# Attention scores from two float32r parts of q and k, in four strips of 32 rows

## The edit

q and k are split into two float32r parts in place of three bfloat16 parts. The four products of parts over 8 elements fill 32 rows, and each of the four heads of a group has its own 32 of the 128 rows, in the operand from memory as in the one held in the array; no rows are zero. The low part is made after the transpose (one copy and one subtraction of 512 columns) in place of three rounds on VectorE and ScalarE before it. A stack is loaded by 13 DMAs in place of 5. Stack 0 is loaded at step 18 in place of 26 in iterations 2 to 5, at 23 in place of 27 in iteration 1, and the uses of the lent bank that prepare q and k are moved earlier.

```diff
@@ -43,9 +43,8 @@
 GB = H // HG
-NPART = 3
-SROWS = NPART * NPART * DH
-KROWS = P
+NPART = 2
+KH = NPART * NPART * DH
 VA = DH + 1
@@ -126,20 +125,20 @@
     Stage(0, 1, logits=(6, 10, 12), late=20),
-    Stage(1, 2, qkv=((1, (2, 3, 4, 5, 6), (12, 14, 15)), (2, (11, 13, 15, 16, 18), (24, 25, 26))), late=27),
-    Stage(2, 6, qkv=((2, (2, 4, 6, 10, 13), (19, 21, 24)),), wo=((-2, 28, 30),), ffn=FK, late=26),
+    Stage(1, 2, qkv=((1, (2, 3, 4, 5, 6), (11, 12)), (2, (10, 13, 14, 15, 16), (21, 22))), late=23),
+    Stage(2, 6, qkv=((2, (2, 3, 4, 6, 9), (15, 17)),), wo=((-2, 28, 30),), ffn=FK, late=18),
     Stage(6, 7, wo=((-2, 28, 30),), ffn=FK_LAST, late=24),
...
-SPLIT_ACT = {1: "squares", 3: "roots", 5: "first", 7: "second"}
-SPLIT_DVE = {2: ("sums",), 4: ("time",), 6: ("rest",), 8: ("last",)}
-
-SPLIT_ALONE = {1: ("squares", "sums"), 2: ("roots",), 4: ("time", "first"), 5: ("rest",), 6: ("second",), 7: ("last",)}
+SPLIT_ACT = {1: "squares", 3: "roots"}
+SPLIT_DVE = {2: ("sums",), 4: ("time",)}
+
+SPLIT_ALONE = {1: ("squares", "sums"), 2: ("roots",), 4: ("time",)}
 HEAD_HB = 2
...
 HEAD_USES = ([u for hb in range(HEAD_HB) for u in [("vT", hb, 0)] + [("qkv", hb, j) for j in range(HJ)]]
-             + [("part", hb, t) for hb in range(HEAD_HB) for t in range(NPART)])
+             + [("part", hb, w) for hb in range(HEAD_HB) for w in range(2)])
 RANK_AT = 17
@@ -158,7 +157,7 @@
-    qk_d = nc.dram_tensor("qk_parts", (2, B, GB, NPART, DH * HG, S), BF16, kind="Internal").ap()
+    qk_d = nc.dram_tensor("qk_parts", (2, B, H, NPART, DH, S), F32, kind="Internal").ap()
     v_d = nc.dram_tensor("v_aug", (B, GB, P, JT, HG * VA), F32, kind="Internal").ap()
@@ -202,12 +200,11 @@
         rest = sb("rest", [P, HJ, 2 * D])
-        qss = sb("qss", [P, 2 * HJ * GB, HG])
-        parts = sb("parts", [P, NPART, HJ, 2 * D], BF16)
-        partT = sb("partT", [P, NPART, 2, HJ * P], BF16)
+        qss = sb("qss", [P, 2 * HJ * H])
+        partT = sb("partT", [P, NPART, 2, HJ * P], F32R)
         vbuf = sb("vbuf", [P, GB, HJ, HG * VA])
-        qst = [sb(f"qst{k}", [KROWS, HG, S], BF16) for k in range(2)]
-        kst = [sb(f"kst{k}", [KROWS, HG, S], BF16) for k in range(2)]
+        qst = [sb(f"qst{k}", [P, S], F32R) for k in range(2)]
+        kst = [sb(f"kst{k}", [P, S], F32R) for k in range(2)]
         vst = [sb(f"vst{k}", [P, JT, HG * VA]) for k in range(2)]
@@ -313,23 +310,23 @@
-            def store_part(b, half, t, src=partT):
-
-                dst = qk_d.rearrange("w b g t n (a s) -> w b t a g n s", a=2)
-                for w in range(2):
-                    sp.dma_start(dst[w, b, t, half], src[:, t, w, :]).then_inc(s["part_stored"], 16)
+            def store_part(b, half, w, src=partT):
+
+                dst = qk_d.rearrange("w b h t c (a s) -> w b t a h c s", a=2)
+                for t in range(NPART):
+                    sp.dma_start(dst[w, b, t, half], src[:, t, w, :].bitcast(F32)).then_inc(s["part_stored"], 16)
...
-                k_rows = qk_d.rearrange("w b g t n s -> w (b g) (t n) s").rearrange("w g (tc h) s -> w g tc (h s)", h=HG)
-                q_rows = qk_d.rearrange("w b g t (c h) s -> w (b g) t c (h s)", h=HG)
-                sp.dma_start(kst[par][0:SROWS].rearrange("r h s -> r (h s)"),
-                             k_rows[1, bass.ds(g, 1)].to_broadcast((NPART, NPART * DH, HG * S))
-                             ).then_inc(stack_loaded[par], 16)
-                for r in range(NPART):
-                    rows = slice(NPART * DH * r, NPART * DH * (r + 1))
-                    sp.dma_start(qst[par][rows].rearrange("r h s -> r (h s)"),
-                                 q_rows[0, g, r:r + 1].to_broadcast((NPART, DH, HG * S))
+                q_rows = qk_d.rearrange("w b (g h) t c s -> w (b g) h (t c) s", h=HG)
+                k_rows = qk_d.rearrange("w b (g h) t c s -> w (b g) (h t) c s", h=HG)
+                for i in range(HG * NPART):
+                    rows = slice(NPART * DH * i, NPART * DH * (i + 1))
+                    sp.dma_start(kst[par][rows].bitcast(F32), k_rows[1, g, i:i + 1].to_broadcast((NPART, DH, S))
+                                 ).then_inc(stack_loaded[par], 16)
+                for h in range(HG):
+                    rows = slice(KH * h, KH * (h + 1))
+                    sp.dma_start(qst[par][rows].bitcast(F32), q_rows[0, g, h:h + 1].to_broadcast((NPART, NPART * DH, S))
                                  ).then_inc(stack_loaded[par], 16)
@@ -492,18 +483,11 @@
                     A(rest[:], qk[:], ACT.Square).then_inc(s["qksq_ready"], 1)
-                elif part == "roots":
+                else:
                     act.wait_ge(s["qkss_ready"], hb + 1)
                     A(qss[:], qss[:], ACT.Sqrt, bias=1.0 + EPS).then_inc(s["q0_ready"], 1)
-                elif part == "first":
-                    act.wait_ge(s["comp0"], affine(hb, 2, 2))
-                    A(parts[:, 0], qk[:], ACT.Copy).then_inc(s["p0_ready"], 1)
-                else:
-                    act.wait_ge(s["rest_ready"], hb + 1)
-                    A(parts[:, 1], rest[:], ACT.Copy).then_inc(s["p1_ready"], 1)
-
-            for part, hb in (("squares", 0), ("roots", 0), ("first", 0), ("squares", 1), ("second", 0), ("roots", 1),
-                             ("first", 1), ("second", 1)):
+
+            for part, hb in (("squares", 0), ("roots", 0), ("squares", 1), ("roots", 1)):
                 if part == "squares":
@@ -690,40 +674,31 @@
-            tq = qss[:].rearrange("p (j w g) h -> p j w g h", j=HJ, w=2)
+            tq = qss[:].rearrange("p (j w n) -> p j w n", j=HJ, w=2)
             def split(part, hb, qk=qk, rest=rest):
-                wgc = qk[:].rearrange("p j (w g c h) -> p j w g c h", w=2, g=GB, c=DH)
-                sums = rest[:].rearrange("p j n -> p (j n)").rearrange("p (n c h) -> p n h c", c=DH, h=HG)[:, :, :, 1:]
+                heads = qk[:].rearrange("p j (w n c) -> p j w n c", w=2, c=DH)
+                sums = rest[:].rearrange("p j n -> p (j n)").rearrange("p (n c) -> p n c", c=DH)[:, :, 1:]
                 if part == "squares":
...
                 elif part == "roots":
-                    q_and_k = qss[:].rearrange("p n h -> p (n h)")
                     dve.wait_ge(s["qkss_ready"], hb + 1)
-                    root(q_and_k, q_and_k, root_tmp, 1.0 + EPS).then_inc(s["q0_ready"], 1)
-                elif part == "first":
-                    dve.wait_ge(s["comp0"], affine(hb, 2, 2))
-                    V.tensor_copy(parts[:, 0], qk[:]).then_inc(s["p0_ready"], 1)
-                elif part == "second":
-                    dve.wait_ge(s["rest_ready"], hb + 1)
-                    V.tensor_copy(parts[:, 1], rest[:]).then_inc(s["p1_ready"], 1)
+                    root(qss[:], qss[:], root_tmp, 1.0 + EPS).then_inc(s["q0_ready"], 1)
                 elif part == "sums":
...
                     V.tensor_reduce(qss[:], sums, AX.X, ALU.add).then_inc(s["qkss_ready"], 1)
-                elif part == "time":
+                else:
                     dve.wait_ge(s["q0_ready"], hb + 1)
-                    V.tensor_scalar(wgc[:, :, 0, :, 0, :], tq[:, :, 0], -1.0, None, ALU.mult).then_inc(s["comp0"], 1)
-                    V.tensor_copy(wgc[:, :, 1, :, 0, :], tq[:, :, 1]).then_inc(s["comp0"], 1)
-                elif part == "rest":
-                    dve.wait_ge(s["p0_ready"], hb + 1)
-                    V.tensor_tensor(rest[:], qk[:], parts[:, 0], ALU.subtract).then_inc(s["rest_ready"], 1)
-                else:
-                    dve.wait_ge(s["p1_ready"], hb + 1)
-                    V.tensor_tensor(parts[:, 2], rest[:], parts[:, 1], ALU.subtract).then_inc(s["p2_ready"], 1)
-
-            def part_copy(src, t, partT=partT):
-                V.tensor_copy(partT[:, t].rearrange("p w s -> p (w s)"), src).then_inc(s["lent_read"], 1)
+                    V.tensor_scalar(heads[:, :, 0, :, 0], tq[:, :, 0], -1.0, None, ALU.mult).then_inc(s["comp0"], 1)
+                    V.tensor_copy(heads[:, :, 1, :, 0], tq[:, :, 1]).then_inc(s["comp0"], 1)
+
+            def read_part(src, hb, w, partT=partT):
+
+                V.tensor_copy(partT[:, 0, w], src).then_inc(s["part_hi"], 1)
+                dve.wait_ge(s["part_hi"], affine(hb, 2, w + 1))
+                V.tensor_tensor(partT[:, 1, w], src, partT[:, 0, w].bitcast(F32), ALU.subtract
+                                ).then_inc(s["lent_read"], 1)
@@ -737,7 +712,7 @@
                 else:
-                    part_copy(bank(src, BF16), n, (partT, partT_1)[hb])
+                    read_part(bank(src), hb, n, (partT, partT_1)[hb])
@@ -750,18 +725,12 @@
                 head_use("qkv", 1, j)
-            split("rest", 0)
             head_use("part", 0, 0)
             split("sums", 1, qk_1, rest_1)
-            split("last", 0)
             head_use("part", 0, 1)
             split("time", 1, qk_1, rest_1)
-            head_use("part", 0, 2)
-            split("rest", 1, qk_1, rest_1)
             head_use("part", 1, 0)
```

(48 more changed lines are left out.)

## The program it belongs to

```python
def proj_h(w):                                   # q and k
    hh = w.reshape(B, T, h, dh)
    sp = jnp.clip(hh[..., 1:], -5.0, 5.0)
    x0 = jnp.sqrt(1.0 + jnp.sum(sp ** 2, axis=-1, keepdims=True) + EPS)
    return jnp.transpose(jnp.concatenate([x0, sp], axis=-1), (0, 2, 1, 3))
sc = (-jnp.einsum('bhqi,bhki->bhqk', q[..., :1], k[..., :1])
      + jnp.einsum('bhqc,bhkc->bhqk', q[..., 1:], k[..., 1:])) / dh ** 0.5
at = jax.nn.softmax(sc, axis=-1)
out = jnp.einsum('bhqk,bhkc->bhqc', at, vv)
...
x = x + _L0_attn_ref(xn, ...) + _L0_ffn_ref(xn, ...)
```

## The kernel as it stood

| what | value |
|---|---|
| three timed runs | 903.22, 908.14, 909.77 us (median 908.14) |
| span of the profiled execution | 903.9 us |
| PE / DVE / ACT / POOL busy | 765.8 / 494.1 / 584.6 / 150.5 us |
| granted TensorE clock, mean | 0.932 |
| exponentials (L522) | 512 instructions, mean 1022 ns |
| score products (L1228) | 1024 instructions, 279.4 us busy |
| products with the values (L1211) | 2048 instructions, 272.8 us busy |
| steps in 300 to 700 us | 118 (472 score products) |
| PE idle before L1228, ended by the last load of a stack | 92.5 us in 8 waits |
| of these in 300 to 700 us | 16.0 us in 4 waits |

### One profiled run, no edit

The page is one execution under the profiler, slowest core; times in us unless marked ns, Lnnn a source line. Parts: engine busy times, 40 slices in busy tenths (PEclk is TensorE's granted clock), DMA queues, the critical chain, the costliest instruction groups (busy, mean ns, idle before and its releaser), DMA issues.

```text
span 903.9 us, 14421 instructions
## 1 busy us (share of the span) xinstructions
PE 765.8 (85%) x4932; PEld 328.4 (36%) x4932; DVE 494.1 (55%) x1315; ACT 584.6 (65%) x684; POOL 150.5 (17%) x152
## 2 busy tenths in 40 slices
PE   1623998999749999799998999899998989999961
PEld 0310331222124445354453455444444444431211
DVE  7683266176215664456654565455663776527537
ACT  1312778877626786468765687566975767789850
POOL 7000006776000000000000000000000000057770
PEclk9955999999969999899998999989999989999985
DMA  3024302223412223221232223322234220132320
GB/s 105 26 74 184 158 29 75 93 90 105 155 63 78 80 97 115 100 97 55 96 120 104 81 86 99 119 80 73 86 107 131 96 70 11 51 94 77 97 76 23
DMA packets 39366, 80.31 MB, mean 89 GB/s; under 512 B 5152, under 2 KB 27680, under 8 KB 37024
## 3 DMA queue, kind: packets, MB, share of 16 engines
q1 hardware_dynamic: 35232, 71.42, 22.9%
q0 software_dynamic: 4096, 8.40, 3.1%
HBM read 54.63 MB, written 25.17 MB: 88 GB/s over the span
## 4 chain that ended last, share of the span: by engine, by line
PE 57%; DMA 15%; DVE 11%; POOL 7%; ACT 4%; issue 4%; SPq 3%; POOLq 0%; DVEq 0%
PE ps L1211 17%; PE ps L1228 16%; DMA vst<-v_aug 10%; PE ps L1276 10%; PE ps L1243 5%; PE ps L1148 4%; POOL v_all L453 3%; POOL xn_all L453 3%; ACT ex L522 3%; PE ps L1172 3%; DMA qk_parts<-partT 3%; SPq L331 2%; DVE xn_all L612 1%; PE ps L1178 1%; DMA qk_parts<-ex 1%
## 5 line engine op out<-in xcount | busy, mean ns | idle before, releaser
L522 ACT ACTIVATE ex<-ps 128x1024 f32<-128x1024 f32 x512 | 496.5, 1022 | 207.4 <-PE ps L1228 205.9
L1228 PE MATMUL ps<-qst,kst 128*128 128x512 bf16 x1024 | 279.4, 390 | 63.8 <-DMA vst<-v_aug 60.5
L1211 PE MATMUL ps<-ex,vst 128*9 128x512 f32 x2048 | 272.8, 605 | 4.3 <-DVE osb L1012 4.0
L1228 PEld LDWEIGHTS ps<-qst,kst 128*128 128x128 bf16 x1024 | 87.3, 100 | 208.9 <-ACT ex L522 88.7
L453 POOL DMA_INDIRECT xn_all<-expert_out,slot x32 | 31.7, 989 | 586.1 <-DMA expert_out<-ys_s 576.7
L1276 PE MATMUL ps<-xs_hi,w_hi 128*128 128x256 f32 (+1 forms) x234 | 77.0, 329 | 5.8 <-DVE xs_hi L1055 3.8
L1276 PEld LDWEIGHTS ps<-xs_hi,w_hi 128*128 128x128 f32 (+1 forms) x234 | 42.0, 180 | 106.9 <-issue 82.8
L1012 DVE COPY osb<-ps 128x512 f32<-128x512 f32 x32 | 22.1, 691 | 97.3 <-PE ps L1211 97.3
L1211 PEld LDWEIGHTS ps<-ex,vst 128*9 128x9 f32 x2048 | 30.4, 88 | 116.6 <-issue 107.0
L444 POOL DMA_INDIRECT expert_in<-xn_all,slot x64 | 64.1, 1001 | 42.1 <-DVE slot L832 22.9
L518 ACT ACTIVATE th<-ps 128x256 f32<-128x256 f32 (+1 forms) x117 | 44.9, 383 | 40.1 <-PE ps L1276 40.1
(11 more groups left out here) (185 smaller groups left out, 635.0 us busy)
## 6 DMA issues: line engine op xcount, KB each, us to landing
w_ex<-wpack SPq DMA_DIRECT2D x39, 544.0 KB, 3.3
kst<-qk_parts SPq DMA_DIRECT2D x16, 576.0 KB
qst<-qk_parts SPq DMA_DIRECT2D x48, 192.0 KB
qk_parts<-partT SPq DMA_DIRECT2D x42, 128.0 KB
xs_s<-expert_in SPq DMA_DIRECT2D x39, 128.0 KB, 3.4
expert_out<-ys_s SPq DMA_DIRECT2D x39, 128.0 KB, 1.7
expert_in<-w_ex SPq DMA_DIRECT2D x9, 512.0 KB, 7.5
v_aug<-vbuf SPq DMA_DIRECT2D x8, 288.0 KB, 2.5
```

The costliest lines, as they stand in the source:

```text
L522: A(ex[:, st % 2, 2 * hp:2 * hp + 2, :], ps[:, 2 * hp:2 * hp + 2, :], ACT.Exp, scale=DH ** -0.5, bias=SHIFT).then_inc(s["exp_done"], 1)
L1211: last = M(bank(O_BANK)[32 * h:32 * h + VA, :], vst[par][:, kb, h * VA:(h + 1) * VA], ex[:, st % 2, h, :], start=(kb == 0), stop=(kb == JT ...
L1228: last = M(ps[:, h, :], kst[par][:, h, kb * P:(kb + 1) * P], qst[par][:, h, qh * QH:(qh + 1) * QH], start=True, stop=True)
```

## Timing with the edit

Faster: a run takes 4.1% less time than it did.

| | before | after |
|---|---|---|
| timed runs, median | 908.14 us | 870.29 us (869.0 to 870.8) |
| ratio to before | | 0.9588, 95% interval 0.9548 to 0.9627 |
| span of the profiled execution | 903.9 us | 867.2 us |
| granted TensorE clock, mean | 0.932 | 0.924 |

The kernel is 38 us faster: clear of noise, but a third of the forecast 113 us, and outside the range.

What follows compares the result with a forecast made beforehand. TensorE was taken to bound the expert iterations (busy 95.8 us of 100, ScalarE 70.0). 908 - 96 (expert steps) - 5 (plain steps) - 22 (loads) + 6 (more issues) = 791; predicted 795 us, range 765 to 848.

Steps and rivals of the forecast that it cites:

- The four strips run side by side, 0.25 to 0.3 us for a step.: Score products in expert iterations: four strips on different rows and banks run together, 0.25 to 0.3 us a step instead of 1.03.
- I count 0.6 us times 160 steps: 96 us.: Expert iterations 2 to 5 and 6: TensorE's 3.25 us a step falls 0.75 to 2.5; 0.6 counted for mutual waits, 96 us.
- The plain steps: 5 us.: In the 96 plain steps the exponentials already set the pace, so the change gains only 5 us.
- Four steps earlier saves 6 us at the end of iteration 1.: Last load of iteration 1, issued at 242 us and holding TensorE until 260: four steps earlier saves about 6 us.
- The waits of the expert iterations should vanish, 16 us.: Waits for loads in the expert iterations, 4 us each, should vanish: 16 us saved.
- Eight more issues delay the start by 6 us.: Eight more issues for a load, about 0.8 us each, delay the start by 6 us, unless shorter splitting gives it back.
- The other side: Strips run serially, 0.19 us weight loads exposed: scores 1.7 us a step, 0.7 more in 160 steps, about 1,000 us; slower 0.05.

## Review

### Why the prediction was wrong

**Main cause.** The kernel got 38 us faster at two places that the speed of the score products hardly touches: the borders between the iterations, and the start. Inside the expert iterations the faster products only paid for what the rest of the change cost there. With all heads in one strip of 32 rows, so that the score products run one after another, an expert iteration took 113.1 us; with four strips it took 102.5, and before the change 108.9.

- The borders between iterations 2 to 5 gave 26.5 us. The stack for the next iteration used to be issued at step 26 and held TensorE for 16.0 us in four waits; at step 18 it comes in time. Behind three of the waits the clock had fallen to 0.5 for 6.8 us, behind the fourth for 3.4; this is gone as well, and the granted clock of these iterations rose from 0.97 to 1.00. Issued at step 22 instead, in a run that also moved the uses of the lent bank, the same borders took 14.2 us more.
- The start gave 14.2 us. The stacks no longer have rows to fill with zeros, and without those fills on GpSimd the normalisation of the first batch on VectorE took 2.15 us in place of 11.87. With the same bytes filled again, by fills of half the size, the first exponential came 7.1 us later and the kernel took 5 us more (ratio 0.9640 against 0.9588, with overlapping intervals). By the two chains of waits, 9.8 of the 14.2 us are the shorter normalisation, 4.7 the shorter splitting of q and k, 4.5 the faster landing of its last store, and 5.0 were lost again on the load; only the fills were tested by a run.

**"The four strips run side by side, 0.25 to 0.3 us for a step."** Side by side is right: they start 3 ns apart. The size was off, as the price came from two float32r products in the middle of a group. From the first score to the product with the values are 0.44 us. With all heads in one strip the second product started 0.34 us after the first and the later ones 0.236 us after the one before; with one pair of products made twice in four strips, the second pair also started 0.34 us after the first product. So four products at once take as long as one; the first of a group takes 0.10 us more than a later one, and the change to strips of columns 0.09 us. One after another, the four would hold their strip for 1.04 us (the fourth starts 0.80 us after the first, and takes 0.236), so the gain is 3.1 times. The Trainium skill (TensorE: Matmul & The Clock Gate, Measured speedup vs the span model) states 3.07 times for four strips of rows with 512 columns; the traces agree. Another 0.1 us goes before the scores: the first of them starts 0.20 us after the product before it, where it was 0.11. TensorE was relieved of 14.2 us in an iteration of 32 steps, 0.44 us a step, not 0.75.

**"I count 0.6 us times 160 steps: 96 us."** This is the step that failed, and the greatest part of the error. It took the sum of an engine's work for the time of a step. The 30 inner steps of each of iterations 2 to 5 took 0.55 us more than before, not 18 us less. Where TensorE's 14.2 us of an iteration and this half microsecond went:

- 6.8 us to the schedule of the lent bank, the one PSUM bank that projections, transposes and the experts' results share. The change moved the projections and transposes for q and k from steps in which nothing else used the lent bank to steps 3, 9 and 17, in which an expert tile or the attention sums use it too. With them back on free steps the inner steps took 362.5 us in place of 389.7, and the kernel 860.2 us in place of 873 (0.9588 of the 910.8 us that the kernel before took on the same chip); up to 1.5 us of the 6.8 is a wait at step 28 for the store of an expert tile, which the later load no longer held up. Only with this edit are the inner steps shorter than before the change, when they took 387.5 us: by 6.3 us an iteration.
- The remaining 8 us to three engines that take turns with single buffers. The scores' four banks have no second set, so in a light step TensorE waits for ScalarE's 1.94 us, and in a heavy one ScalarE can't run ahead. With half of the exponentials left out, 6 us of waits before scores went, but the iteration fell by about 2 us only. The other way round, about 7 us more of TensorE's work in the inner steps, by one pair of score products made twice, made them only 1.9 us longer. With half of the exponentials the wait next in line was this one: the store of an expert tile, issued behind the stack's 13 DMAs, landed after 15 us and held the next. That single buffers are what makes the waits is read from the waits in the traces; no run gave the scores a second set of banks. I compared the average, 2.5 us of TensorE beside 2.4 of ScalarE; the steps take between 1.8 and 5.2 us.

**"The plain steps: 5 us."** Iterations 0, 1 and 7 got 3.7 us longer together. That ScalarE paces them was right (with half of the exponentials those of iteration 7 spanned 63.5 us in place of 72.7). But TensorE's clock fell in them: in iteration 0 from 0.96 to 0.87, in the steps of iteration 7 from 1.00 to 0.92. In iteration 7 one step accounts for more than the loss: it took 6.3 us in place of 3.6, because TensorE waited for VectorE to empty the bank of the sums, and the clock fell to 0.5 during that wait:

```profile
801.10 1.90 PE L1175 MATMUL ps<-ex,vst 128*9 128x512 f32 x8 [1.95 <-DVE osb L981]
```

**"Four steps earlier saves 6 us at the end of iteration 1."** The last step of that iteration took 21.6 us in place of 18.7. The first issue came 3 us earlier in the iteration, but from it to the landing the load takes 23.1 us where it took 17.8: its transfers keep two of the 16 DMA engines busy (52 GB/s), where they kept three (about 80).

**"The waits of the expert iterations should vanish, 16 us."** They did, and the borders gave more, 26.5 us. The prediction left out what the fallen clock cost after each wait: TensorE worked some 18 us at half clock there, which is 9 us by my estimate.

**"Eight more issues delay the start by 6 us."** The issues did get 5 us longer, 8 in place of 3. The first load took 23.2 us from its first issue to its landing in place of 18.2; as at least two packets are under way from 2 us after the first issue until the landing, it is the narrower transfer more than the number of issues that sets this. But the first exponential came 14.2 us earlier, most of it by the fills. The page and the trace showed both sides of it, the normalisation in the chain of waits and GpSimd busy in the first slice, and I didn't read them against the diff.

**The other side**, that the strips run one after another and a weight load of 0.19 us no longer hides, did not happen: even in one strip later products start 0.236 us apart, so that the loads hide. With all heads in one strip the kernel took 980 us, near the 1,000 forecast for it, but in part for another reason: iterations 0 and 1, which have no expert tiles, took 60 us more together, iteration 0 nearly all at the lower clock, while the expert iterations at full clock grew by 10.6 us each.

### What to carry to other kernels

When an engine's work shrinks in a loop in which three engines hand single buffers to each other, don't subtract the saving from the step: take the steps one by one, and ask what each then waits for. A change of schedule that travels with a faster instruction is measured by itself; here the moved uses of one bank cost as much inside the iterations as the instruction brought there, and with them undone the kernel was 13 to 14 us faster still. Price an instruction by its place: the first of a group and the one behind a change of strips cost more than one in the middle. And read the diff for what it deletes: the zero fills on an engine "off the path" were worth 5 to 7 us when they were put back in smaller pieces.

### What the hardware showed unexpectedly

- A VectorE instruction on SBUF waited out a whole GpSimd fill: single normalisations of up to 3.61 us beside fills of 3.52, up to 1.90 beside fills of 1.8, and 0.33 at the least. The Trainium skill (SBUF — State Buffer, SBUF: two separate sides) calls the pair of ports that the two engines share "an exclusive lock, not a bandwidth split"; the traces agree.
- A TensorE that is busy all the time can stay at the lower clock: 49.74 us busy of 50, with scores in 32 of the 128 rows one after another, at 0.52. It had waited 30 us before, and the clock rose only 48 us after the first scores; in the kernel after, with four strips at once and the same wait before, it rose after 8 us. Over iteration 0 the clock was 0.87 with four strips and 0.96 with 128 rows. The same kernel with one strip had 1.00 in the expert iterations.
- The loads of a stack keep as many of the 16 DMA engines busy as they have copies in their outermost dimension: two in the kernel after (share 0.13, 52 GB/s), three in the kernel before (0.19, 78 GB/s). That the one follows from the other is my reading of two layouts. The last transfer landed 14.7 to 15.4 us after its issue. A store issued right behind them (an expert tile) took 14.6 to 15.0 us too, where its median is 1.8; that it stands behind them on the same engines is likely, not shown.
- A longer loop can cost time where no engine works: with 64 more products in an iteration, TensorE stood 2.2 to 2.5 us before the first scores of iterations 3 to 5, waiting for nothing in the profile, and 22 packets of instructions were fetched between 370 and 650 us, where the shorter loop fetched none.
